# State-space layer with FFN on eight cores: the prefix's B rows by fp32 products from one fp32 copy instead of by bf16 products from three parts

## The chip, the cores and the metric

The kernel runs on all 8 cores of one Trainium2 chip, and each core runs the same program on its own data without talking to the others. The metric is the device time of one execution in microseconds (us), which is that of the slowest core. The engines are called TensorE (PE in the profile, its weight loads PEld), VectorE (DVE), ScalarE (ACT), GpSimd (POOL) and SyncE (SP).

## The reference

The reference is a state-space (Mamba) layer with a layer norm, and an FP4-quantised gated FFN with a second one. What matters here is the scan:

```
xc = silu(conv(x @ W_in) + conv_b);  ssm = xc @ W_x
B, C = ssm[..., :16], ssm[..., 16:32]
dt = softplus(ssm[..., -1:] + dt_bias);  A = -exp(A_log)
step: h = h * exp(dt * A) + (dt * xc) * B;  y = sum over states of h * C
```

The sequences are 2 x 2048 tokens with 128 features, 256 channels and 16 states.

## The kernel before

Each core owns 512 tokens of one sequence. It needs the state h that the tokens ahead of its own leave behind, so it first works through a prefix of 1536 tokens in reversed order, in which tokens that lie ahead of the sequence have B set to zero by `w_valid`. The prefix goes in two stages: stage 0 with 512 tokens (`c` = 0) and stage 1 with 1024 (`c` = 1). The own tokens are the third (`SEG`). In the prefix no scan over the states is needed: with the running sum `lag` of dt, the final state of channel p and state s is a weighted sum over tokens of exp(lag * A) * u * B, with u = dt * xc. So for each state s of a stage these steps run:

- TensorE spreads the row B[s] over all 128 partitions, by a product of a "pick" column (broadcast to 128 columns) with the array that holds B and C, into a PSUM bank (`row`, L484). Stage 0 takes one product of 512 columns for a row, stage 1 two. Two banks (or pairs of banks) alternate, so row(c, s + 2) waits until VectorE has read row(c, s).
- ScalarE computes exp(lag * A) for both halves of the channels (`weights`, L714).
- For most states GpSimd multiplies that by u (`weigh_u`, L1128 and L1133), and VectorE multiplies by the row and sums over the tokens in one instruction (`sum_half`, L955). For the states in `VEC_STATES` VectorE itself first forms u times row (`drive_step`, L937 and L941), and GpSimd does nothing.

Every engine runs its program in the order in which it is written, and the loops over s carry extra work for the next stage at fixed steps (the `AT_` constants). On TensorE, behind the row for state s + 2, in stage 0 these are the convolution of stage 1 in four pieces of two products (L408), the products `r` for its dt logits (L424) and `bc` for its B and C (L434); in stage 1 the same for the own tokens, with two products `z` (L415). VectorE does `clamp` (L899, waits for r), `softplus` (L906) and the scan `run_lag` (L918) between the sums, ScalarE SiLU, exp and log.

B and C leave PSUM in three bf16 parts, high, middle and low, stacked on 3 x 32 partitions of `bc_parts` (96 x 2048), and a row product adds the three parts by three ones in its pick column. For stage 0 VectorE and ScalarE make the parts between `clamp(0)` and the first `drive_step` (L1060, L1062, L730, L1066). For stage 1 and the own tokens ScalarE casts a part (`take_bc`, L690), TensorE subtracts it in PSUM by a product with minus the identity (`less`, L445), and ScalarE casts the rest again. The own tokens' B and C rows (`seg_rows`, L554) are made in the same way, in the 512-token scan that follows the prefix, and then come the output projection and the FFN.

Of the kernel before, what the change touches and what calls it, by code (L numbers as in the profile page):

```python
# [20 lines left out]
BF16 = mybir.dt.bfloat16  # L21
# [41 lines left out]
AT_Z = 4  # L63
AT_R = (4, 6)
AT_BC = (6, 7)
AT_LESS = (9, 9)
AT_LESS2 = (9, 11)

AT_SILU = (8, 7)
AT_DT = (11, 10)  # L70
AT_HIGH = (11, 9)
AT_MID = (12, 12)
AT_THIRD = (15, 13)

AT_CLAMP = (6, 7)
AT_SOFTPLUS = (7, 9)
# [67 lines left out]
def mamba_ffn_program(nc, x_pre, x_seg, x_rows, pack, taps, w_in_d, w_out_d, w_ffn, out):  # L144
    ctx = ExitStack()
    with ctx:
        def sb(name, shape, dt=F32):
            return ctx.enter_context(nc.sbuf_tensor(name, shape, dt))
# [4 lines left out]
        def sem(name):  # L153
            return ctx.enter_context(nc.semaphore(name))
# [29 lines left out]
        silu_z = sb("silu_z", [P, NH, T])  # L184
        pick_row = sb("pick_row", [ROWS, 2 * NS], BF16)
        neg_eye = sb("neg_eye", [(N_SPLIT - 1) * 2 * NS, 2 * NS], BF16)
        bc_rest = sb("bc_rest", [4 * NS, T])
        bc_parts = sb("bc_parts", [ROWS, ALL_T], BF16)
        dt = sb("dt", [P, NH, ALL_T])
        u = sb("u", [P, NH, ALL_T])  # L190
        lag = sb("lag", [P, NH, 1 + N_PRE_T])
# [194 lines left out]
        def _(pe):  # L386
# [48 lines left out]
                              start=half == 0, stop=half == NH - 1)  # L435
                last.then_inc(bc_done, 1)

            def less(c, part):

                if c == 1 and part == 1:  # L440
                    pe.wait_ge(neg_ready, 1)
                pe.wait_ge(bc_part, (c - 1) * (N_SPLIT - 1) + part + 1)
                taken = slice((part - 1) * 2 * NS, part * 2 * NS)
                for piece in range(PIECES[c]):
                    last = mm(piece_of(bc_bank[c], piece)[0:2 * NS], neg_eye[taken, :], bc_parts[taken, tokens(c, piece)],  # L445
                              start=False, stop=True, skip_group_check=True)
                last.then_inc(rest_done, 1)
# [22 lines left out]
            def row(c, s):  # L470

                if s == 0:
                    pe.wait_ge(bc_ready, c + 1)
                if (c, s) == (0, 0):
                    pe.wait_ge(pick_ready, 1)
                if s >= N_BROW:
                    row_read(c, s - N_BROW)
                if (c, s) == (1, 0):
                    pe.wait_ge(acc_done, sums(*last_vec(1, 0)))
                if (c, s) == (1, 1):  # L480
                    row_read(0, NS - 2)
                    row_read(0, NS - 1)
                for piece in range(PIECES[c]):
                    last = mm(piece_of(row_bank(c, s), piece), pick_row[:, s:s + 1].broadcast_to([ROWS, P]),  # L484
                              bc_parts[:, tokens(c, piece)], start=True, stop=True)
                last.then_inc(b_rep, 1)

            def turn_weights(n):
# [23 lines left out]
            for s in range(NS):  # L512
                if s + N_BROW < NS:
                    row(0, s + N_BROW)
                if s == AT_TAPS: conv(1, 0, 0, range(0, 2))
                if s == AT_TAPS + 1: conv(1, 0, 0, range(2, 4))
                if s == AT_TAPS + 2: conv(1, 0, 1, range(0, 2))
                if s == AT_TAPS + 3: conv(1, 0, 1, range(2, 4))
                if s == AT_R[0]: r(1, 0)
                if s == AT_R[0] + 1: r(1, 1)  # L520
                if s == AT_BC[0]: bc(1, 0)
                if s == AT_BC[0] + 1: bc(1, 1)
                if s == AT_LESS[0]: less(1, 1)
                if s == AT_LESS2[0]: less(1, 2)
                if s == AT_ZERO: zero_r()
                if s == NS - 2: row(1, 0)
            row(1, 1)
            for s in range(NS):
                if s + N_BROW < NS:
                    row(1, s + N_BROW)  # L530
                if s == AT_SEG_TAPS: conv(SEG, 0, 0, range(0, 2))
                if s == AT_SEG_TAPS + 1: conv(SEG, 0, 0, range(2, 4))
                if s == AT_SEG_TAPS + 2: conv(SEG, 1, 0, range(0, 2))
                if s == AT_SEG_TAPS + 3: conv(SEG, 1, 0, range(2, 4))
                if s == AT_Z:
                    z(0)
                    z(1)
                if s == AT_R[1]: r(SEG, 0)
                if s == AT_BC[1]: bc(SEG, 0)
                if s == AT_LESS[1]: less(SEG, 1)  # L540
                if s == AT_LESS2[1]: less(SEG, 2)
                if s == AT_TURN:
                    for part in range(3):
                        turn_weights(part)

            def seg_rows(s):

                for banks, first, at, read, reads, done in ((seg_b_bank, 0, s, sdrive_ready, NH, sb_rep),
                                                            (seg_c_bank, 2, NS + s, c_ready, 1, sc_rep)):
                    if s < 2:  # L550
                        row_read(N_PRE - 1, NS - N_BROW + first // 2)
                    else:
                        pe.wait_ge(read, (s - 1) * reads)
                    mm(banks[s % 2][:, :], pick_row[:, at:at + 1].broadcast_to([ROWS, P]), bc_parts[:, tokens(SEG)],  # L554
                       start=True, stop=True).then_inc(done, 1)

            def skip():
# [106 lines left out]
        def _(act):  # L664
# [19 lines left out]
            def take_bc(c, part):  # L684

                if part == 0:
                    act.wait_ge(bc_done, sum(PIECES[0:c + 1]))
                else:
                    act.wait_ge(rest_done, (c - 1) * (N_SPLIT - 1) + part)
                nc.scalar.copy(bc_parts[part * 2 * NS:(part + 1) * 2 * NS, tokens(c)],  # L690
                               bc_bank[c][0:2 * NS]).then_inc(bc_part if part < N_SPLIT - 1 else bc_ready, 1)

            def log_exp(c):

# [185 lines left out]
        def _(vec):  # L880
# [349 lines left out]
```

## Time and profile before

| | |
|---|---|
| median of 3 runs | 220.91 us (220.57 to 220.96) |
| the profiled execution | 221.78 us, span 220.0 us on core 2, the slowest |
| spans of the 8 cores | 214.1 to 220.0 us |
| busy share of the span | VectorE 84%, TensorE 66%, GpSimd 59%, ScalarE 57% |
| stage 0, stage 1, own tokens, rest | about 31 to 73, 73 to 129, 129 to 184, 184 to 220 us |

A share is a mean over stages with different limits. In the rows below, an instruction's line is that of the kernel before; a bracket at the end of a timeline row is the idle time of the engine ahead of it and what ended it. An fp32 product leaves two records in the trace, a bf16 product one, so "x4" in a row of fp32 products means two products. A product's record runs on for a while after the next one has started. PEclk is the granted clock of TensorE as a share of 2.4 GHz; 0.50 is the lower level, 1.2 GHz.

### The profile page before, as it was taken

How to read it: one execution, taken by the hardware profiler on the slowest of the kernel's cores; microseconds unless marked ns; L12 is line 12 of the kernel's file. 1: busy time of each engine (PE TensorE's matmuls, PEld its weight loads, DVE VectorE, ACT ScalarE, POOL GpSimd, SP SyncE). 2: the span in 40 equal slices, each digit the busy share in tenths (PEclk: the TensorE clock that was granted, in tenths of full speed). 3: DMA queues.
4: the chain of work that ended last, by engine and by line, in shares of the span. 5: the costliest groups of instructions: out<-in, count | busy, mean ns of one | idle time of the engine just before them, and what ended most of it. 6: DMA issues, size and time to landing. Idle time of an engine off the chain costs nothing.

```text
span 220.0 us, 1654 instructions; the slowest of 8 cores (214.1 to 220.0 us)
## 1 busy us (share of the span) xinstructions
PE 144.7 (66%) x384; PEld 55.8 (25%) x386; DVE 185.0 (84%) x336; ACT 126.3 (57%) x181; POOL 130.8 (59%) x84
## 2 busy tenths in 40 slices
PE   6198977785933299758314554957575775888761
PEld 2043332230100043211000320413122221543551
DVE  0297879718999989979798999999999999679981
ACT  2126579796499774991997848364544520045332
POOL 1000069968569999997799905766667572060024
PEclk9769999969665559975755588699999999999999
DMA  5960000000000000000000000000000000000001
GB/s 60 276 199 0 0 0 1 0 4 0 0 0 0 0 0 0 1 0 1 0 0 0 0 0 0 0 0 4 0 0 0 0 0 0 0 1 1 3 0 48
DMA packets 2698, 3.31 MB, mean 15 GB/s; under 512 B 256, under 2 KB 1920, under 8 KB 2688
## 3 DMA queue, kind: packets, MB, share of 16 engines
q1 hardware_dynamic: 2688, 3.20, 5.7%
q8 instruction: 3, 0.05, 0.1%
q14 instruction: 7, 0.06, 0.1%
HBM read 2.94 MB, written 0.26 MB: 15 GB/s over the span
## 4 chain that ended last, share of the span: by engine, by line
issue 30%; POOL 20%; PE 20%; DVE 18%; ACT 7%; DMA 3%; POOLq 0%; SPq 0%; DVEq 0%; ACTq 0%
POOL weight L1133 16%; PE kd_banks L408 9%; PE kd_banks L434 4%; DMA taps_bc<-in_taps 3%; ACT weight L714 3%; PE kd_banks L424 3%; DVE lag L982 3%; DVE kd_banks L971 3%; DVE weight L955 2%; ACT bc_parts L690 2%; PE row_banks L484 1%; POOL rstd L1153 1%; PE kd_banks L569 1%; ACT xc L678 1%; DVE row_banks L937 1%
## 5 line engine op out<-in xcount | busy, mean ns | idle before, releaser
L714 ACT ACTIVATE weight<-lag,a_neg 128x512 f32<-128x512 f32 (+1 forms) x64 | 54.5, 924 | 8.7 <-DVE weight L955 6.1
L1133 POOL TENSOR_TENSOR weight<-weight,u 128x1024 f32<-128x1024 f32 x22 | 51.1, 2359 | 2.7 <-ACT weight L714 2.5
L955 DVE SCALAR_TENSOR_TENSOR weight<-weight,row_banks 128x512 f32<-128x512 f32 (+1 forms) x54 | 46.3, 901 | 3.6 <-POOL weight L1133 2.1
L1145 POOL TENSOR_TENSOR dt<-lag,xc 128x1024 f32<-128x1024 f32 (+1 forms) x15 | 34.1, 2275 | 23.3 <-PE kd_banks L569 14.3
L484 PE MATMUL row_banks<-bc_parts,pick_row 96*128 96x512 bf16 x48 | 20.8, 510 | 33.6 <-DVE weight L955 31.0
L982 DVE TENSOR_TENSOR_SCAN lag<-weight,h,kd_banks 128x512 f32<-128x512 f32 x32 | 39.2, 1271 | 0.0
L569 PE MATMUL kd_banks<-dt,packed 128*128 128x512 f32 x64 | 31.3, 615 | 2.9 <-DVE dt L990 1.6
L1128 POOL TENSOR_TENSOR weight<-weight,u 128x1024 f32<-128x1024 f32 x12 | 27.9, 2360 | 5.5 <-ACT weight L714 5.5
L408 PE MATMUL kd_banks<-pre_t,w_conv 128*128 128x512 f32 x48 | 24.0, 646 | 5.3 <-DVE w_conv L1041 5.3
L1120 POOL TENSOR_TENSOR u<-dt,xc 128x1024 f32<-128x1024 f32 (+1 forms) x3 | 9.2, 3082 | 28.9 <-DVE dt L906 28.9
L765 ACT COPY xc<-row_banks 128x512 f32<-128x512 f32 x16 | 9.4, 585 | 23.9 <-POOL dt L1145 20.6
L554 PE MATMUL row_banks<-bc_parts,pick_row 96*128 96x512 bf16 x32 | 10.8, 422 | 17.8 <-DVE kd_banks L971 15.4
L758 ACT ACTIVATE weight<-dt,a_neg 128x512 f32<-128x512 f32 x32 | 21.2, 716 | 0.0
L971 DVE TENSOR_TENSOR kd_banks<-u,row_banks 128x512 f32<-128x512 f32 x32 | 20.4, 686 | 0.0
L484 PEld LDWEIGHTS row_banks<-bc_parts,pick_row 96*128 96x128 bf16 x48 | 3.8, 107 | 55.8 <-DVE weight L955 44.4
L569 PEld LDWEIGHTS kd_banks<-dt,packed 128*128 128x128 f32 x64 | 12.5, 198 | 16.0 <-issue 7.9
L1151 POOL TENSOR_TENSOR rstd<-mean_var,eps 128x1 f32<-128x1 f32 x8 | 1.6, 194 | 24.5 <-DVE mean_var L1008 24.5
L408 PEld LDWEIGHTS kd_banks<-pre_t,w_conv 128*128 128x128 f32 x48 | 9.7, 208 | 17.1 <-issue 11.2
L941 DVE TENSOR_TENSOR kd_banks<-u,row_banks 128x1024 f32<-128x1024 f32 x10 | 12.3, 1227 | 0.7 <-PE row_banks L484 0.5
L955 DVE SCALAR_TENSOR_TENSOR weight<-weight,kd_banks 128x1024 f32<-128x1024 f32 x10 | 12.2, 1218 | 0.5
L424 PE MATMUL kd_banks<-xc,packed 128*128 128x512 f32 x16 | 10.1, 765 | 2.9 <-ACT xc L678 2.9
L899 DVE TENSOR_SCALAR dt<-kd_banks,packed 128x512 f32<-128x512 f32 (+1 forms) x6 | 5.3, 923 | 6.1 <-PE kd_banks L424 6.1
(126 smaller groups left out, 206.8 us busy)
## 6 DMA issues: line engine op xcount, KB each, us to landing
gate<-in_w_ffn SPq DMA_DIRECT2D x1, 560.0 KB, 7.3
taps_bc<-in_taps SPq DMA_DIRECT2D x2, 256.0 KB, 7.8
pre_t<-in_x_pre SPq DMA_DIRECT2D x1, 512.0 KB, 7.8
pre_t<-in_x_pre SPq DMA_DIRECT2D x1, 257.5 KB, 7.8
seg_t<-in_x_seg SPq DMA_DIRECT2D x1, 257.5 KB, 6.8
x_res<-in_x_rows SPq DMA_DIRECT2D x1, 256.0 KB, 8.1
out<-out_rows SPq DMA_DIRECT2D x4, 64.0 KB, 1.6
packed<-in_pack SPq DMA_DIRECT2D x1, 133.5 KB, 8.2
```

The costliest lines, as they stand in the source:

```text
L408: last = mm(piece_of(conv_bank[c][half], piece), w_conv[:, tap, half * P:(half + 1) * P], moving, start=tap == 0, stop=tap == NTAP - 1)
L424: last = mm(piece_of(r_bank[c], piece), w_x[:, half, 2 * NS:2 * NS + 1].broadcast_to([P, P]), xc[:, half, tokens(c, piece)], start=half == ...
L484: last = mm(piece_of(row_bank(c, s), piece), pick_row[:, s:s + 1].broadcast_to([ROWS, P]), bc_parts[:, tokens(c, piece)], start=True, stop ...
L569: mm(y_bank[half][:, :], ident, prod_at(s, half), start=False, stop=s == NS - 1).then_inc(summed, 1)
L714: fn(weight_at(c, s, half), lag[:, half, tokens(c)], ACT.Exp, scale=a_neg[:, half, s:s + 1]).then_inc(w_ready, 1)
L758: fn(weight_at(SEG, s, half), dt[:, half, tokens(SEG)], ACT.Exp, scale=a_neg[:, half, s:s + 1]).then_inc(w_ready, 1)
L955: V.scalar_tensor_tensor(w, w, 1.0, by, ALU.mult, ALU.mult, accum_out=acc[:, c, half, s:s + 1]).then_inc(acc_done, 1)
L971: V.tensor_tensor(d_bank[half], u[:, half, tokens(SEG)], seg_b_bank[s % 2], ALU.mult).then_inc(sdrive_ready, 1)
L982: V.tensor_tensor_scan(h_at(s, half), weight_at(SEG, s, half), d_bank[half], h0[:, half, s:s + 1], ALU.mult, ALU.add).then_inc(h_ready, 1)
L1128: G.tensor_tensor(w, w, u[:, :, tokens(c)], ALU.mult).then_inc(z_weighted, 1)
L1133: G.tensor_tensor(w, w, u[:, half, tokens(c)], ALU.mult).then_inc(z_weighted, 1)
L1145: G.tensor_tensor(prod_at(s, at), h_at(s, at), row, ALU.mult).then_inc(prod_ready, 1)
```

## The change

In the prefix, B and C are copied once from PSUM to `bc_pre` (32 x 1536, fp32): for stage 0 by VectorE, for stage 1 by ScalarE (`keep_bc`). The row products of the prefix take the fp32 pick columns from `packed` and the 32 rows of `bc_pre`. The own tokens keep the three parts, in a `bc_parts` of 96 x 512.

```diff
-        bc_rest = sb("bc_rest", [4 * NS, T])
-        bc_parts = sb("bc_parts", [ROWS, ALL_T], BF16)
+        bc_pre = sb("bc_pre", [2 * NS, N_PRE_T])
+        bc_parts = sb("bc_parts", [ROWS, T], BF16)
...
                 if s == 0:
                     pe.wait_ge(bc_ready, c + 1)
-                if (c, s) == (0, 0):
-                    pe.wait_ge(pick_ready, 1)
...
                 for piece in range(PIECES[c]):
-                    last = mm(piece_of(row_bank(c, s), piece), pick_row[:, s:s + 1].broadcast_to([ROWS, P]),
-                              bc_parts[:, tokens(c, piece)], start=True, stop=True)
+                    last = mm(piece_of(row_bank(c, s), piece), pick[0:2 * NS, s:s + 1].broadcast_to([2 * NS, P]),
+                              bc_pre[:, tokens(c, piece)], start=True, stop=True)
                 last.then_inc(b_rep, 1)
...
-                if s == AT_LESS[0]: less(1, 1)
-                if s == AT_LESS2[0]: less(1, 2)
...
+            def keep_bc():
+
+                act.wait_ge(bc_done, sum(PIECES[0:2]))
+                nc.scalar.copy(bc_pre[:, tokens(1)], bc_bank[1][0:2 * NS]).then_inc(bc_ready, 1)
...
-            act.wait_ge(bc_high, 1)
-            nc.scalar.copy(bc_parts[2 * NS:4 * NS, tokens(0)], bc_rest[2 * NS:4 * NS, 0:LEN[0]]).then_inc(bc_mid, 1)
...
-                    if s == AT_HIGH[c]: take_bc(n, 0)
-                    if s == AT_MID[c]: take_bc(n, 1)
-                    if s == AT_THIRD[c]: take_bc(n, 2)
+                    if (c, s) == (0, AT_HIGH[0]): keep_bc()
+                    if (c, s) == (1, AT_HIGH[1]): take_bc(0)
+                    if (c, s) == (1, AT_MID): take_bc(1)
+                    if (c, s) == (1, AT_THIRD): take_bc(2)
...
-            high, mid, low = (bc_parts[n * 2 * NS:(n + 1) * 2 * NS, tokens(0)] for n in range(N_SPLIT))
-            rest = bc_rest[2 * NS:4 * NS, 0:LEN[0]]
             vec.wait_ge(bc_done, 1)
-            V.tensor_copy(high, k_bank[1][0:2 * NS, 0:LEN[0]]).then_inc(bc_part, 1)
-            vec.wait_ge(bc_part, 1)
-            V.tensor_tensor(rest, k_bank[1][0:2 * NS, 0:LEN[0]], high, ALU.subtract).then_inc(bc_high, 1)
+            V.tensor_copy(bc_pre[:, tokens(0)], bc_bank[0][0:2 * NS, :]).then_inc(bc_ready, 1)
             softplus(0)
             run_lag(0)
-            vec.wait_ge(bc_mid, 1)
-            V.tensor_tensor(low, rest, mid, ALU.subtract).then_inc(bc_ready, 1)
```

On TensorE, from the second r product of stage 1 on (an `x4` counts products here, not records), the order before:

```order
L424 MATMUL kd_banks<-xc,packed 128x512 x2
L484 MATMUL row_banks<-bc_parts,pick_row 128x512
L434 MATMUL kd_banks<-xc,w_valid 32x512 x2
L484 MATMUL row_banks<-bc_parts,pick_row 128x512
L434 MATMUL kd_banks<-xc,w_valid 32x512 x2
L484 MATMUL row_banks<-bc_parts,pick_row 128x512
L460 MATMUL kd_banks<-zeros 128x512 x2
L484 MATMUL row_banks<-bc_parts,pick_row 128x512
L445 MATMUL kd_banks<-bc_parts,neg_eye 32x512 x4
L484 MATMUL row_banks<-bc_parts,pick_row 128x512 x10
```

and with the change:

```order
L422 MATMUL kd_banks<-xc,packed 128x512 x2
L478 MATMUL row_banks<-bc_pre,packed 128x512
L432 MATMUL kd_banks<-xc,w_valid 32x512 x2
L478 MATMUL row_banks<-bc_pre,packed 128x512
L432 MATMUL kd_banks<-xc,w_valid 32x512 x2
L478 MATMUL row_banks<-bc_pre,packed 128x512
L456 MATMUL kd_banks<-zeros 128x512 x2
L478 MATMUL row_banks<-bc_pre,packed 128x512 x11
```

The rows stand at the same places; the four products of `less` between row(0,11) and row(0,12) are gone, and the next eleven products are all rows.

On ScalarE, around the casts of stage 1's B and C, the order before:

```order
L701 ACTIVATE dt<-dt 128x1024 x2
L690 CAST bc_parts<-kd_banks 32x1024
L714 ACTIVATE weight<-lag,a_neg 128x512 x2
L690 CAST bc_parts<-kd_banks 32x1024
L714 ACTIVATE weight<-lag,a_neg 128x512 x6
L690 CAST bc_parts<-kd_banks 32x1024
L714 ACTIVATE weight<-lag,a_neg 128x1024 x16
```

and with the change:

```order
L700 ACTIVATE dt<-dt 128x1024 x2
L681 COPY bc_pre<-kd_banks 32x1024
L713 ACTIVATE weight<-lag,a_neg 128x512 x8
L713 ACTIVATE weight<-lag,a_neg 128x1024 x16
```

Of three casts with weights of stage 0 between them, one copy at the place of the first is left.

## Rows read from the trace of the kernel before

**Rows 1.** Chain of waits, row(0,0): start us, us, engine, tile, line
```profile
31.28 0.23 PE row_banks L484
```

**Rows 2.** TensorE's timeline, stage 0: start us, us, instructions, [idle before, its releaser]
```profile
32.82 0.39 PE L484 MATMUL row_banks<-bc_parts,pick_row 96*128 96x512 bf16 x1 [1.11 <-DVE row_banks L937]
...
35.45 0.39 PE L484 MATMUL row_banks<-bc_parts,pick_row 96*128 96x512 bf16 x1 [0.53 <-DVE weight L955]
...
38.38 0.39 PE L484 MATMUL row_banks<-bc_parts,pick_row 96*128 96x512 bf16 x1 [0.81 <-DVE weight L955]
38.60 1.88 PE L408 MATMUL kd_banks<-pre_t,w_conv 128*128 128x512 f32 x4
40.32 0.38 PE L484 MATMUL row_banks<-bc_parts,pick_row 96*128 96x512 bf16 x1
...
44.63 3.04 PE L424 MATMUL kd_banks<-xc,packed 128*128 128x512 f32 x4 [1.99 <-ACT xc L678]
```

**Rows 3.** VectorE's timeline, stage 0: the clamp
```profile
50.28 2.48 DVE L899 TENSOR_SCALAR dt<-kd_banks,packed 128x1024 f32<-128x1024 f32 x2 [5.66 <-PE kd_banks L424]
```

**Rows 4.** VectorE's timeline, stage 1
```profile
82.11 1.23 DVE L941 TENSOR_TENSOR kd_banks<-u,row_banks 128x1024 f32<-128x1024 f32 x1 [0.52 <-PE row_banks L484]
83.25 1.21 DVE L955 SCALAR_TENSOR_TENSOR weight<-weight,row_banks 128x1024 f32<-128x1024 f32 x1
...
96.31 1.22 DVE L955 SCALAR_TENSOR_TENSOR weight<-weight,row_banks 128x1024 f32<-128x1024 f32 x1 [1.08 <-POOL weight L1133]
```

**Rows 5.** TensorE's timeline, end of stage 0 and stage 1
```profile
68.02 1.03 PE L484 MATMUL row_banks<-bc_parts,pick_row 96*128 96x512 bf16 x2 [4.26 <-DVE weight L955]
...
76.77 1.03 PE L484 MATMUL row_banks<-bc_parts,pick_row 96*128 96x512 bf16 x2 [2.79 <-DVE weight L955]
77.60 3.62 PE L408 MATMUL kd_banks<-seg_t,w_conv 128*128 128x512 f32 x4
81.01 1.06 PE L484 MATMUL row_banks<-bc_parts,pick_row 96*128 96x512 bf16 x2
...
100.89 3.15 PE L434 MATMUL kd_banks<-xc,packed 128*32 128x512 f32 x4
```

**Rows 6.** Instructions on tile bc_parts: duration ns min/median/max, first and last start
```profile
L690 ACT CAST bc_parts<-kd_banks x6: 573/788/1002, 59.0 to 117.2; 32x1024 bf16<-32x1024 f32 x3, 32x512 bf16<-32x512 f32 x3
...
L1062 DVE TENSOR_TENSOR bc_rest<-kd_banks,bc_parts x1: 679/679/679, 25.0 to 25.0; 32x512 f32<-32x512 f32 x1
```

**Rows 7.** GpSimd's timeline: its last three products of stage 0
```profile
63.76 6.98 POOL L1128 TENSOR_TENSOR weight<-weight,u 128x1024 f32<-128x1024 f32 x3 [1.67 <-ACT weight L714]
```

**Rows 8.** Stretch, length, busy us (PE, PEld, DVE, ACT, POOL), PEclk: core 2, core 3
```profile
42.00:50.00 8.00, 6.01 (x11) 2.17 (x10) 1.61 (x6) 7.19 (x9) 6.15 (x4) 0.79 0.01 3
...
42.00:50.00 8.00, 5.97 (x14) 1.99 (x14) 4.02 (x6) 7.62 (x11) 6.14 (x4) 1.00 0.01 3
```

**Rows 9.** The same view in stretches of 2 us, core 2
```profile
64.00:66.00 2.00, 0.00 (x0) 0.00 (x0) 2.00 (x2) 2.00 (x4) 2.00 (x1) 0.50 0.00 0
...
104.00:106.00 2.00, 0.58 (x3) 0.09 (x2) 2.00 (x5) 1.92 (x3) 0.15 (x1) 1.00 0.00 0
```

**Rows 10.** VectorE's timeline, stage 0: state 12's halves
```profile
67.88 0.68 DVE L955 SCALAR_TENSOR_TENSOR weight<-weight,row_banks 128x512 f32<-128x512 f32 x1
...
69.09 0.68 DVE L955 SCALAR_TENSOR_TENSOR weight<-weight,row_banks 128x512 f32<-128x512 f32 x1
```

**Rows 11.** TensorE's weight loads, stage 0
```profile
33.48 0.19 PEld L408 LDWEIGHTS kd_banks<-pre_t,w_conv 128*128 128x128 f32 x1 [0.24 <-issue]
...
35.45 0.10 PEld L484 LDWEIGHTS row_banks<-bc_parts,pick_row 96*128 96x128 bf16 x1 [1.35 <-DVE weight L955]
```

**Rows 12.** Busy us by engine and granted clock, by stage, core 2
```profile
24.00:31.00 7.00, 7.00 (x17) 3.04 (x17) 5.82 (x7) 4.38 (x8) 2.36 (x1) 1.00 0.00 0
...
73.00:97.00 24.00, 17.75 (x39) 6.77 (x40) 21.87 (x33) 17.82 (x19) 24.00 (x12) 0.78 0.00 0
...
129.00:184.00 55.00, 38.02 (x91) 14.10 (x91) 54.97 (x66) 27.72 (x45) 33.97 (x15) 0.94 0.00 0
```

More of the change, by code:

```diff
@@ L65 @@
 AT_BC = (6, 7)
-AT_LESS = (9, 9)
-AT_LESS2 = (9, 11)
+AT_LESS = 9
+AT_LESS2 = 11
 AT_SILU = (8, 7)
@@ L71 @@
 AT_HIGH = (11, 9)
-AT_MID = (12, 12)
-AT_THIRD = (15, 13)
+AT_MID = 12
+AT_THIRD = 13
 AT_CLAMP = (6, 7)
@@ L311, in mamba_ffn_program @@
         bc_part = sem("bc_part")
-        bc_high = sem("bc_high")
-        bc_mid = sem("bc_mid")
         bc_ready = sem("bc_ready")
@@ L436, in bc, with less @@
                 last.then_inc(bc_done, 1)
-            def less(c, part):
-                if c == 1 and part == 1:
+            def less(part):
+                if part == 1:
                     pe.wait_ge(neg_ready, 1)
-                pe.wait_ge(bc_part, (c - 1) * (N_SPLIT - 1) + part + 1)
+                pe.wait_ge(bc_part, part)
                 taken = slice((part - 1) * 2 * NS, part * 2 * NS)
[L444 to L447, printed above, removed]
+                mm(bc_bank[SEG][0:2 * NS], neg_eye[taken, :], bc_parts[taken, :],
+                   start=False, stop=True, skip_group_check=True).then_inc(rest_done, 1)
             def row_read(c, s):
@@ L539, in _ @@
                 if s == AT_BC[1]: bc(SEG, 0)
-                if s == AT_LESS[1]: less(SEG, 1)
-                if s == AT_LESS2[1]: less(SEG, 2)
+                if s == AT_LESS: less(1)
+                if s == AT_LESS2: less(2)
                 if s == AT_TURN:
@@ L549, in seg_rows @@
                                                             (seg_c_bank, 2, NS + s, c_ready, 1, sc_rep)):
+                    if s == 0 and first == 0:
+                        pe.wait_ge(pick_ready, 1)
                     if s < 2:
@@ L553, in seg_rows @@
                         pe.wait_ge(read, (s - 1) * reads)
-                    mm(banks[s % 2][:, :], pick_row[:, at:at + 1].broadcast_to([ROWS, P]), bc_parts[:, tokens(SEG)],
+                    mm(banks[s % 2][:, :], pick_row[:, at:at + 1].broadcast_to([ROWS, P]), bc_parts[:, :],
                        start=True, stop=True).then_inc(done, 1)
@@ L682, in silu_of_z, with take_bc @@
                 fn(silu_z[:, half], d_bank[half], ACT.Silu).then_inc(z_ready, 1)
-            def take_bc(c, part):
+            def keep_bc():
+                act.wait_ge(bc_done, sum(PIECES[0:2]))
+                nc.scalar.copy(bc_pre[:, tokens(1)], bc_bank[1][0:2 * NS]).then_inc(bc_ready, 1)
+            def take_bc(part):
                 if part == 0:
-                    act.wait_ge(bc_done, sum(PIECES[0:c + 1]))
+                    act.wait_ge(bc_done, sum(PIECES))
                 else:
-                    act.wait_ge(rest_done, (c - 1) * (N_SPLIT - 1) + part)
-                nc.scalar.copy(bc_parts[part * 2 * NS:(part + 1) * 2 * NS, tokens(c)],
-                               bc_bank[c][0:2 * NS]).then_inc(bc_part if part < N_SPLIT - 1 else bc_ready, 1)
+                    act.wait_ge(rest_done, part)
+                nc.scalar.copy(bc_parts[part * 2 * NS:(part + 1) * 2 * NS, :],
+                               bc_bank[SEG][0:2 * NS]).then_inc(bc_part if part < N_SPLIT - 1 else bc_ready, 1)
             def log_exp(c):
```

## Prediction

> **What bounds the kernel now.** I read the chain of waits first, then each engine's timeline for the two prefix stages, then the granted clock by windows. Stage 0 is the first 512 prefix tokens (about 31 to 73 us), stage 1 the other 1024 (73 to 129 us); row(c, s) is the product that spreads B row s of stage c, one 512-column product in stage 0 and two in stage 1. The chain enters stage 0 through TensorE: row(0,0) runs as soon as the convolution ahead of it ends, and VectorE starts when that row lands [rows 1]. From then on TensorE works in program order, and between the rows stand the convolution pieces of stage 1, then the products r, whose result VectorE's clamp awaits for 5.66 us [rows 2, 3]. So until the clamp at 50.28 us TensorE is on the path. After it VectorE has no idle left in stage 0; in stage 1 it waits up to state 7 for little more than 0.52 us for a row and 1.08 us for GpSimd [rows 4], so a row that is late by more than their slack is paid for.
>
> **What the change does to each price.** A bf16 row holds TensorE for 0.22 us at full clock (38.38 to 38.60); two fp32 convolution products hold it for 1.72 us (38.60 to 40.32), so 0.86 each [rows 2]. The fp32 row has the same 512 columns, so I price it at 0.86: 0.64 more. At half clock the same reading gives 0.42 against 1.71 (76.77 to 77.60 for two bf16 rows, 77.60 to 81.01 for two fp32 products), 1.29 more [rows 5]. No row shows fp32 on 32 partitions; the bounds are 0.22, the row's own price now, and 0.86. I take 0.86, the row nearest in type and columns. There are 48 such products, 31 us more work at full clock on an engine that is busy for 66% of the span.
>
> What goes: VectorE's subtraction and its second cast at the start, 0.68 each, ScalarE's cast there, two of ScalarE's three casts for stage 1, 1.00 each, and four of the six small products that subtract the parts [rows 6]. I cost all of these at nothing. VectorE's two are covered by the convolution that ends at 31.28 us, ahead of row(0,0) [rows 1]. ScalarE's two let GpSimd start its last three products of stage 0 up to 1.67 us sooner [rows 7], but VectorE, full there, is no sooner. If VectorE had slack, 1.67 us would be the gain.
>
> **The sum, from row(0,0) on.**
> *A, to the end of the convolution pieces.* Row(0,0) lands 0.64 later, and with it the drive of state 0, row(0,2), which waits for that drive, and row(0,3) behind it. Row(0,3) adds 0.64 before the next drive, row(0,4) waits for the sums behind that drive and adds 0.64 before its convolution piece, row(0,5) adds 0.64 before the last piece. Row(0,1) and row(0,2) fit into waits of 1.11 and 0.53 us [rows 2]. So the last piece ends 4 x 0.64 = 2.56 us later, at 44.82 instead of 42.26 (40.32 + 0.22 + 1.72).
> *B, r and the clamp.* Row(0,7) stands between the two r products: +0.64. But TensorE's idle time ahead of r shrinks, because row(0,6) now fills 0.64 of it. On this core r ran at half clock for a while after that idle (0.79 granted over 42 to 50 us), as on three others; four of the eight cores kept full clock, core 3 among them (1.00) [rows 8]. From r's start to the clamp it took 5.65 us here; at full clock the four products, the row and some 0.3 us of latencies are 4 x 0.86 + 0.22 + 0.3 = 3.96, so 1.69 less. I take full clock: 0.64 - 1.69 = -1.05. With half clock it would be +1.3.
> *C, the rest of stage 0.* At full clock nothing is late. But the lag scan leaves TensorE idle for 4.26 us ahead of row(0,13) [rows 5], the clock is at half from then on (0.50 at 64 to 66 us) [rows 9], and now the rows after it come at half clock: 1.71 each. VectorE does a state in 1.21 us (67.88 to 69.09) [rows 10]. Row(0,13), released when state 11 ends, lands 1.9 us later and is wanted 1.2 us later: 0.7 late. Rows 14 and 15 are late by another 0.5 each (1.71 - 1.21). Row(1,0) lies behind them with 3.4 us at half clock or 1.7 at full: 0.3 to 2.0 late. That is 2.0 to 3.7; I take 2.8. The lower bound is 0 (the clock stays full).
> *D, stage 1 to state 7.* Row(1,2) is released when state 0 ends (S). At full clock: row 1.72, convolution 1.72, row(1,3) 1.72, landing at S + 5.35. VectorE does three operations of state 1 and one of state 2, 1.15 each (82.11 to 83.25 is one, start to start) [rows 4], and wants it at S + 4.6: 0.75 late. From the release of row(1,5) to the drive of state 8, VectorE has eight of these, 9.2 us; TensorE first ends a convolution piece (row 4 and the piece take 3.44 from the release of row 4, and row 5 is released 2.3 after row 4, so 1.1 is left) and then runs row 5, a piece, row 6, the two z products, row 7 and row 8, six blocks of 1.72, so 1.1 + 10.3 + 0.2 = 11.6: 2.4 late. From 3.15 go the 1.6 that VectorE waits there now [rows 4]: +1.55. Ahead of row(1,2) TensorE idles 2.79 us now [rows 5]; an idle of 1.99 us ahead of r [rows 2] cost four of eight cores their clock, so row(1,2) and its piece may run at half, up to 3.4 more. I take half of that, 1.6: D is +3.2, from 1.6 to 5.
> *E, the rest of stage 1.* The B and C product of the own tokens ran at half clock for 3.15 us behind a row at 0.83 [rows 5]; denser work should hold the clock: 1.72 + 1.72, a gain of 0.5. Row(1,14) comes 0.8 late for its drive. +0.3, from -0.5 to +2 (half clock, with four rows late by 0.5 each).
> *F, weight loads.* A row that waits for VectorE must first load its weights. The fp32 load takes 0.19 us, the bf16 load 0.10 [rows 11]: +0.1 on three such rows that lie on the path, +0.3. The Trainium skill (TensorE: Matmul & The Clock Gate, LDWEIGHTS) prices a load by its columns, about 107 ns for 128; by that F would be about 0 and the sum 7.8. This trace has the fp32 load at 190 ns, so the measurement decides.
>
> Sum: 2.56 - 1.05 + 2.8 + 3.2 + 0.3 + 0.3 = 8.1 us. After 129 us nothing changes but line numbers: VectorE is then busy for 54.97 of 55 us [rows 12] and the own tokens' rows stay bf16. The profiled execution took 221.78 us with a span of 220.0, 0.87 above the median of 220.91; its span would become 228.1. Against the median I predict **229.0 us**.
>
> **Rivals.**
> 1. *The clock stays full.* The fp32 rows fill TensorE's gaps so well that C is 0 and D is 1.6: 2.56 - 1.05 + 0 + 1.6 + 0.3 + 0.3 = 3.7, so 224.6. For it: core 3 and three others kept 1.00 through the idle ahead of r. Against it: the lag scan's idle, twice as long.
> 2. *The clock does not rise in stage 1.* If products on 32 partitions do not bring the clock up, the 22.3 us of D (13 blocks of 1.72) become 44.6, 21.6 more than the 23 us that this stretch takes now, so with A, B, C and E some 28 us: 249. For it: now, with thin bf16 rows, TensorE runs at half clock from 68 to 81 us [rows 5]. Against it: the B and C product, whose output is 32 rows, ran from 100.89 us [rows 5] and the clock was back at 1.00 at 104 us [rows 9].
> 3. *Dense work on all cores lowers the clock.* With all eight cores dense in D, the granted clock could be held at about 0.8, as the mean of 73 to 97 us is now (0.78) [rows 12]; then 22.3 becomes 28.6, 6.3 more, less the 1.6 already counted: 233.7. Against it: from 24 to 31 us TensorE is dense on this core and the clock is 1.00 [rows 12]. The Trainium skill (TensorE: Matmul & The Clock Gate, Part 1) says that a die is held at 13/16 once three of its cores run dense products; no row here shows it.
> 4. *Faster.* If an fp32 product on 32 partitions cost no more than half of 0.86, say 0.43, A would be 0.85, row(0,7) 0.21, C 0 and D about -1.2 (the waits of 1.6 mostly gone), so with the clock kept in B (-1.69): 0.85 + 0.21 - 1.69 - 1.2 - 0.5 = -2.3, 218.6. It decides at a row of about 0.5 us at full clock. Against it: no fp32 product of 512 columns here takes under 0.86.
>
> **Chances and range.** Forecast 0.68, rival 1 0.15, rival 2 0.05, rival 3 0.05, rival 4 0.04, and 0.03 that gains and losses cancel. The range: low is rival 1 with F at 0, 224.3; high is the forecast with r at half clock (+2.4), C at 3.7 (+0.9) and D at 5 (+1.8): 13.2, so 234.1. Over 0.2%, about what a measurement can tell from no change: faster 0.04, same 0.03, slower 0.93.
>
> **What would show it.** Row products as pairs of records, 0.86 us per product at full clock, and TensorE's busy time up by some 30 us; VectorE's clamp about 1.5 us later (51.8); TensorE waited for by VectorE at rows 13 to 15 of stage 0 and at rows 3 and 6 to 8 of stage 1; a granted clock near 1.00 over most of 83 to 105 us; ScalarE's copies of B gone from the chain; the own tokens' stage as long as now (about 55 us). Wrong would be: a row product under 0.5 us, VectorE waiting for GpSimd instead of TensorE in stage 1, or a granted clock of 0.50 throughout stage 1.

## The result, and the profile after

The changed kernel takes 253.57 us (median of 4 runs, 251.63 to 263.38), against 220.94 us (4 runs, 220.57 to 222.32) for the kernel before in the same session: a ratio of 1.145, 95% interval 1.130 to 1.161. Medians and ranges here and below take in every execution, while the ratios leave out those that fell into a slower state of the chip (two of the four of the change, 252.08 and 263.38 us). The execution profiled below took 255.06 us, with a span of 253.2 us on core 2, so its rows stand beside those of core 2 before. The direction is the forecast's; the loss is four times as large, and the time lies above the range.

First the page: engines (busy us, share of the span, instructions), the clock granted in 40 slices, the chain that ended last, and three groups (line, engine, operation, tiles, count | busy, mean ns of one | idle before, releaser).

```profile
PE 200.7 (79%) x430; PEld 75.1 (30%) x430; DVE 184.7 (73%) x334; ACT 124.2 (49%) x178; POOL 130.8 (52%) x84
...
PEclk9589979999655555589555555597999999999997
...
PE 50%; issue 24%; DVE 16%; ACT 3%; DMA 3%; POOL 2%; SPq 0%; POOLq 0%; DVEq 0%; ACTq 0%
...
L478 PE MATMUL row_banks<-bc_pre,packed 32*128 32x512 f32 x96 | 73.6, 907 | 15.1 <-DVE weight L953 14.5
L953 DVE SCALAR_TENSOR_TENSOR weight<-weight,row_banks 128x512 f32<-128x512 f32 (+1 forms) x54 | 46.7, 903 | 16.4 <-PE row_banks L478 15.9
...
L939 DVE TENSOR_TENSOR kd_banks<-u,row_banks 128x1024 f32<-128x1024 f32 x10 | 12.3, 1229 | 13.1 <-PE row_banks L478 12.9
```

TensorE is half of the chain. VectorE, at 84% before, is at 73%, and waits for rows alone for 15.9 us ahead of its sums and 12.9 us ahead of its drives. The clock stands at half over slices 12 to 17 and 20 to 26 (about 70 to 108 and 120 to 165 us).

The granted clock by stage (stretch, length, busy us of PE, PEld, DVE, ACT, POOL, then PEclk), core 2 after, answers to [rows 9, 12]:

```profile
73.00:97.00 24.00, 21.55 (x25) 7.32 (x24) 12.83 (x26) 10.27 (x10) 18.16 (x9) 0.50 0.00 0
97.00:106.00 9.00, 9.00 (x11) 2.64 (x10) 6.15 (x9) 3.67 (x4) 4.61 (x3) 0.50 0.00 0
106.00:129.00 23.00, 23.00 (x36) 7.49 (x35) 14.04 (x22) 10.12 (x11) 10.00 (x5) 0.72 0.00 1
```

From 73 to 106 us TensorE is busy for 30.55 of 33 us and gets half of the clock. Before, with idle time between thin rows, the same core was granted 0.78 in the first of these stretches [rows 12]. Of 106 to 129 us the part from about 110 to 120 had full clock. Core 2 is the slowest core and the extreme one: over 97 to 106 us the other seven were granted 0.78 to 0.86. But over 73 to 129 us all eight lie between 0.59 and 0.71, and over 129 to 163 us between 0.50 and 0.60.

TensorE's timeline after (start us, us, instructions, [idle before, its releaser]; an fp32 product is two records, so x4 is two products), answering to [rows 2, 5]:

```profile
34.20 3.27 PE L406 MATMUL kd_banks<-pre_t,w_conv 128*128 128x512 f32 x4
...
41.41 1.12 PE L478 MATMUL row_banks<-bc_pre,packed 32*128 32x512 f32 x2 [0.61 <-DVE weight L953]
42.46 1.99 PE L406 MATMUL kd_banks<-pre_t,w_conv 128*128 128x512 f32 x4
44.38 1.12 PE L478 MATMUL row_banks<-bc_pre,packed 32*128 32x512 f32 x2
...
49.62 1.98 PE L422 MATMUL kd_banks<-xc,packed 128*128 128x512 f32 x4 [1.16 <-ACT xc L672]
...
90.86 3.78 PE L406 MATMUL kd_banks<-seg_t,w_conv 128*128 128x512 f32 x4
94.58 3.78 PE L478 MATMUL row_banks<-bc_pre,packed 32*128 32x512 f32 x4
98.28 3.78 PE L406 MATMUL kd_banks<-seg_t,w_conv 128*128 128x512 f32 x4
...
113.44 1.98 PE L478 MATMUL row_banks<-bc_pre,packed 32*128 32x512 f32 x4
115.34 1.99 PE L413 MATMUL kd_banks<-seg_t,w_in 128*128 128x512 f32 x4
```

Read from start to start, two things show. In stage 0, at full clock, a row holds TensorE for 1.05 us (41.41 to 42.46) and a convolution piece for 1.92 (42.46 to 44.38), where 0.86 and 1.72 were expected: about 0.2 more at each switch. In stage 1 a pair of rows and a piece take 3.70 and 3.72 each; at half clock a piece alone took 3.41 before [rows 5], at full clock 1.72 [rows 2].

TensorE's weight loads after, behind the row at 41.41 and behind the piece at 42.46, show where the 0.2 comes from:

```profile
42.46 0.30 PEld L406 LDWEIGHTS kd_banks<-pre_t,w_conv 128*128 128x128 f32 x2 [0.76 <-issue]
...
44.38 0.29 PEld L478 LDWEIGHTS row_banks<-bc_pre,packed 32*128 32x128 f32 x2 [0.76 <-issue]
```

The piece's first load starts at 42.46, when the row's product is over, and not during it; the next row's load starts at 44.38, when the piece is over.

VectorE's timeline after, answering to [rows 3, 4]:

```profile
54.61 2.48 DVE L897 TENSOR_SCALAR dt<-kd_banks,packed 128x1024 f32<-128x1024 f32 x2 [4.80 <-PE kd_banks L422]
...
81.33 1.22 DVE L953 SCALAR_TENSOR_TENSOR weight<-weight,row_banks 128x1024 f32<-128x1024 f32 x1 [2.11 <-PE row_banks L478]
...
98.39 1.23 DVE L939 TENSOR_TENSOR kd_banks<-u,row_banks 128x1024 f32<-128x1024 f32 x1 [6.19 <-PE row_banks L478]
...
121.72 1.23 DVE L939 TENSOR_TENSOR kd_banks<-u,row_banks 128x1024 f32<-128x1024 f32 x1 [1.22 <-PE row_banks L478]
...
162.82 1.29 DVE L969 TENSOR_TENSOR kd_banks<-u,row_banks 128x512 f32<-128x512 f32 x2 [0.52 <-PE row_banks L548]
```

These are the clamp, the sum of stage 1's state 0, the drives of its states 3 and 8, and the own tokens' first drive. In VectorE's timeline before, the last two stood here:

```profile
97.46 1.23 DVE L941 TENSOR_TENSOR kd_banks<-u,row_banks 128x1024 f32<-128x1024 f32 x1
...
129.34 1.29 DVE L971 TENSOR_TENSOR kd_banks<-u,row_banks 128x512 f32<-128x512 f32 x2
```

The own tokens' first drive came at 129.34 us before and comes 33.48 later; the span grew by 33.2. So all of the loss lies in the two prefix stages.

### The profile page after: what moved, and what is told of

The parts are those of the page before. It is cut to its first block, busy times and chain, and to the rows that moved or that the text cites. A ratio compares the mean times of both kernels' runs of the same rounds, so it can differ in the third digit from the quotient of the medians.

```text
span 253.2 us, 1738 instructions; the slowest of 8 cores (244.5 to 253.2 us)
## 1 busy us (share of the span) xinstructions
PE 200.7 (79%) x430; PEld 75.1 (30%) x430; DVE 184.7 (73%) x334; ACT 124.2 (49%) x178; POOL 130.8 (52%) x84
## 4 chain that ended last, share of the span: by engine, by line
PE 50%; issue 24%; DVE 16%; ACT 3%; DMA 3%; POOL 2%; SPq 0%; POOLq 0%; DVEq 0%; ACTq 0%
PE row_banks L478 25%; PE kd_banks L406 14%; PE kd_banks L422 4%; DMA pre_t<-in_x_pre 3%; DVE lag L980 3%; DVE weight L953 2%; PE kd_banks L432 2%; DVE kd_banks L969 2%; DVE row_banks L935 1%; ACT weight L756 1%; POOL rstd L1145 1%; PE kd_banks L563 1%; ACT xc L672 1%; DVE q_n L864 1%; PE kd_banks L491 1%
## 5 line engine op out<-in xcount | busy, mean ns | idle before, releaser
L478 PE MATMUL row_banks<-bc_pre,packed 32*128 32x512 f32 x96 | 73.6, 907 | 15.1 <-DVE weight L953 14.5
L953 DVE SCALAR_TENSOR_TENSOR weight<-weight,row_banks 128x512 f32<-128x512 f32 (+1 forms) x54 | 46.7, 903 | 16.4 <-PE row_banks L478 15.9
L478 PEld LDWEIGHTS row_banks<-bc_pre,packed 32*128 32x128 f32 x96 | 23.4, 269 | 61.9 <-issue 32.1
L406 PE MATMUL kd_banks<-pre_t,w_conv 128*128 128x512 f32 x48 | 25.8, 686 | 4.9 <-DMA pre_t<-in_x_pre 4.9
L548 PE MATMUL row_banks<-bc_parts,pick_row 96*128 96x512 bf16 x32 | 10.8, 430 | 16.4 <-DVE kd_banks L969 16.4
L939 DVE TENSOR_TENSOR kd_banks<-u,row_banks 128x1024 f32<-128x1024 f32 x10 | 12.3, 1229 | 13.1 <-PE row_banks L478 12.9
L406 PE MATMUL kd_banks<-seg_t,w_conv 128*128 128x512 f32 x16 | 13.3, 980 | 0.0
L672 ACT ACTIVATE xc<-kd_banks,packed 128x512 f32<-128x512 f32 (+1 forms) x6 | 4.9, 828 | 16.4 <-PE kd_banks L406 16.4
```

The source lines that it names most:

```text
L406: last = mm(piece_of(conv_bank[c][half], piece), w_conv[:, tap, half * P:(half + 1) * P], moving, start=tap == 0, stop=tap == NTAP - 1)
L478: last = mm(piece_of(row_bank(c, s), piece), pick[0:2 * NS, s:s + 1].broadcast_to([2 * NS, P]), bc_pre[:, tokens(c, piece)], start=True, s ...
L939: V.tensor_tensor(drive_wide, u[:, half, tokens(c)], row_bank(c, s), ALU.mult).then_inc(drive_done, 1)
L953: V.scalar_tensor_tensor(w, w, 1.0, by, ALU.mult, ALU.mult, accum_out=acc[:, c, half, s:s + 1]).then_inc(acc_done, 1)
```

## The experiments

The changed row differs from the row that the forecast was priced by [rows 2] in one thing that no row of before showed with fp32: it contracts 32 partitions. The rows with B, C and zeros on more partitions compute the same products. Theory 1: the partitions that a product contracts set what it costs TensorE (its switches and its clock). Theory 2: the fp32 work as such does. Theory 3: the values in it do.

| run | time us (runs) | against before, 95% |
|---|---|---|
| the change, 32 partitions | 253.57 (251.63 to 263.38, 4) | 1.145 (1.130 to 1.161) |
| e5_rows64 | 243.4 (242.03 to 244.77, 2) | 1.100 (1.092 to 1.108) |
| e6_rows96 | 234.29 (234.12 to 234.47, 2) | 1.059 (1.053 to 1.065) |
| e1_rows128 | 228.87 (228.66 to 229.34, 4) | 1.032 (1.027 to 1.038) |
| e2_copies128 | 229.73 (228.89 to 230.39, 4) | 1.035 (1.028 to 1.041) |
| e7_stage1_32 | 247.44 (247.13 to 248.26, 4) | 1.119 (1.114 to 1.124) |
| e4_stage0 | 232.28 (230.73 to 234.67, 4) | 1.045 (1.037 to 1.053) |
| e3_bf16_32 | 222.65 (221.35 to 224.78, 10) | 1.004 (1.001 to 1.007) |
| v1_filled | 218.64 (218.03 to 219.03, 6) | 0.988 (0.985 to 0.992) |

The kernel before had a median of 221.25 us beside the first four kernels that ran (e1 to e4) and 221.03 beside the other four. Rows and clocks of a run are those of its slowest core, unless another is named.

### The same fp32 rows on 128 partitions (e1_rows128)

```diff
-        bc_pre = sb("bc_pre", [2 * NS, N_PRE_T])
+        bc_pre = sb("bc_pre", [128, N_PRE_T])
...
+            G.memset(bc_pre[:, :], 0.0).then_inc(pre_zeroed, 1)
...
-                    ... pick[0:2 * NS, s:s + 1].broadcast_to([2 * NS, P])
+                    ... pick[0:128, s:s + 1].broadcast_to([128, P])
```

The two copies write partitions 0 to 31 behind that memset; the other 96 hold zeros.

> The changed kernel with its fp32 B copy on 128 partitions, rows 32 to 127 zero, so that a row product contracts 128 partitions. Theory 1 (the number of partitions): products on 32 partitions neither bring TensorE's clock up nor let the next product's weights load beside them. Then here the clock is near 1.00 over most of stage 1, a convolution piece between rows takes 1.72 us again instead of 1.92, a row 0.86 instead of 1.05, and the time is what the prediction summed for 0.86 us per row: 229 us (224 to 234). Theory 2 (the fp32 work itself, 31 us more of it): clock and time as in the changed kernel, 250 to 255 us.

Measured: 228.87 us. TensorE's timeline, then its loads over the same place:

```profile
38.99 1.13 PE L479 MATMUL row_banks<-bc_pre,packed 128*128 128x512 f32 x2 [0.81 <-DVE weight L955]
39.96 1.88 PE L407 MATMUL kd_banks<-pre_t,w_conv 128*128 128x512 f32 x4
41.67 1.02 PE L479 MATMUL row_banks<-bc_pre,packed 128*128 128x512 f32 x2
42.53 1.88 PE L407 MATMUL kd_banks<-pre_t,w_conv 128*128 128x512 f32 x4
44.25 1.02 PE L479 MATMUL row_banks<-bc_pre,packed 128*128 128x512 f32 x2
46.62 1.98 PE L423 MATMUL kd_banks<-xc,packed 128*128 128x512 f32 x4 [1.35 <-ACT xc L673]
```

```profile
42.10 0.19 PEld L407 LDWEIGHTS kd_banks<-pre_t,w_conv 128*128 128x128 f32 x1 [0.24 <-issue]
```

A row is 0.86 us (41.67 to 42.53) and a piece 1.72 (42.53 to 44.25), and the piece's load at 42.10 runs inside the row. VectorE's timeline and the clock by stage of the same run:

```profile
51.22 2.48 DVE L899 TENSOR_SCALAR dt<-kd_banks,packed 128x1024 f32<-128x1024 f32 x2 [4.61 <-PE kd_banks L423]
...
76.52 1.22 DVE L955 SCALAR_TENSOR_TENSOR weight<-weight,row_banks 128x1024 f32<-128x1024 f32 x1 [0.68 <-PE row_banks L479]
...
87.80 1.23 DVE L941 TENSOR_TENSOR kd_banks<-u,row_banks 128x1024 f32<-128x1024 f32 x1 [2.33 <-PE row_banks L479]
...
104.25 1.23 DVE L941 TENSOR_TENSOR kd_banks<-u,row_banks 128x1024 f32<-128x1024 f32 x1 [0.49 <-PE row_banks L479]
...
136.00 1.29 DVE L971 TENSOR_TENSOR kd_banks<-u,row_banks 128x512 f32<-128x512 f32 x2
```

```profile
73.00:97.00 24.00, 20.81 (x42) 8.46 (x41) 19.77 (x33) 13.41 (x13) 21.05 (x10) 0.89 0.00 0
97.00:106.00 9.00, 8.93 (x21) 3.60 (x19) 6.81 (x12) 7.44 (x10) 3.81 (x2) 1.00 0.00 0
```

So fp32 rows as such cost 7.6 us against before, and 24.7 us of the change's loss go when the same rows contract 128 partitions instead of 32. TensorE is busy for 20.81 of the 24 us from 73 on, less than after (21.55), and is granted 0.89 where it was granted 0.50. Four of e1's eight cores had 1.00 in this stretch, and none less than 0.89.

### Copies instead of zeros (e2_copies128)

```diff
+        pick_q = sb("pick_q", [P, 2 * NS])
+            V.tensor_scalar(pick_q[:, :], pick, 0.25, None, ALU.mult)
...
-                    ... pick[0:2 * NS, s:s + 1].broadcast_to([2 * NS, P])
+                    ... pick_q[:, s:s + 1].broadcast_to([P, P])
```

The B and C products write four copies of their 32 rows (weights repeated four times), and a row adds a quarter of each.

> As e1_rows128, but the 96 further partitions hold copies of B and C instead of zeros, and the pick columns are quarters: four times the data for the same rows. Theory 1: as e1_rows128, 229 us (224 to 234), within 1 us of it. Theory 3 (it is the data that counts for the clock, not the partitions): e1_rows128 stays near 253 us and only this one falls to about 229. Theory 2: both near 253.

Measured: 229.73 us, and its interval overlaps that of e1. The clock was 0.87 over 73 to 97 us and 1.00 over 97 to 106. Zeros or values make no difference that these runs show.

### 64 and 96 partitions (e5_rows64, e6_rows96)

The edit is that of e1 with 64 or 96 in place of 128.

> As e1_rows128 with 64 partitions (32 to 63 zero). Theory 1 has two parts, the weight load that waits at a switch and the clock; this run asks where each ends. If only a product on the full height of the array lets the next load go beside it, the load waits here too and a convolution piece between rows takes 1.92 us; if two quarters do, 1.72. If the clock goes with the number of partitions by degrees, stage 1 is at a mean granted clock between 0.60 and 0.85 and the time 235 to 248 us; if 64 count as much as 128 it is 229 to 232, if as little as 32 it is 250 or more.

> As e1_rows128 with 96 partitions. The kernel before had its bf16 rows on 96 partitions, and there the convolution's load went beside them: so no load waits at a switch here, a convolution piece takes 1.72 us. The clock as with 128: 228 to 231 us. If the clock wants all 128, up to 240.

Measured, in two executions each: 243.4 and 234.29 us. TensorE's timeline with 64 (the view ends inside the last piece), then with 96:

```profile
42.46 1.99 PE L407 MATMUL kd_banks<-pre_t,w_conv 128*128 128x512 f32 x4
44.37 1.12 PE L479 MATMUL row_banks<-bc_pre,packed 64*128 64x512 f32 x2
45.42 1.12 PE L407 MATMUL kd_banks<-pre_t,w_conv 128*128 128x512 f32 x2
```

```profile
41.59 1.02 PE L479 MATMUL row_banks<-bc_pre,packed 96*128 96x512 f32 x2
42.45 1.88 PE L407 MATMUL kd_banks<-pre_t,w_conv 128*128 128x512 f32 x4
44.17 1.02 PE L479 MATMUL row_banks<-bc_pre,packed 96*128 96x512 f32 x2
```

And their clock by stage, 64, then 96:

```profile
73.00:97.00 24.00, 21.55 (x26) 7.17 (x24) 12.83 (x26) 10.27 (x10) 18.16 (x9) 0.52 0.00 0
97.00:106.00 9.00, 8.46 (x19) 3.08 (x19) 8.64 (x13) 4.82 (x5) 5.79 (x4) 1.00 0.00 0
```

```profile
73.00:97.00 24.00, 20.81 (x34) 8.32 (x33) 16.46 (x27) 10.28 (x10) 17.60 (x8) 0.74 0.00 0
```

The two effects part here. With 64 partitions the switches cost what they cost with 32 (row 1.05, piece 1.91), yet the time is 10.2 us shorter, and the clock comes back earlier: over 97 to 106 us all eight cores have 0.94 to 1.00, where the change has 0.50 to 0.86. With 96 no load waits (0.86 and 1.72), yet the time is 5.4 us longer than with 128, with 0.74 instead of 0.89 over 73 to 97 us; the clock was expected to be that of 128 partitions and the time 228 to 231 us, up to 240 if not, and both came out between. So the wait of the load ends between 64 and 96 partitions, while the clock rises step by step with the partitions. A single core can mislead here, so this is the granted clock of all eight cores, lowest to highest:

| partitions | 73 to 97 us | 97 to 106 us | 73 to 129 us |
|---|---|---|---|
| 32 (the change) | 0.50 to 0.57 | 0.50 to 0.86 | 0.59 to 0.71 |
| 64 | 0.50 to 0.65 | 0.94 to 1.00 | 0.71 to 0.77 |
| 96 | 0.71 to 0.94 | 1.00 | 0.84 to 0.90 |
| 128, zeros | 0.89 to 1.00 | 1.00 | 0.90 to 0.97 |
| 128, copies | 0.87 to 1.00 | 1.00 | 0.88 to 0.97 |

The stretches are fixed times, so each run is at a somewhat different place of its program in them; over 73 to 129 us all are in stage 1 for most of the time.

### One stage at a time (e7_stage1_32, e4_stage0)

e7 is e1 with 32 partitions in stage 1:

```diff
+                    rows = P if c == 0 else 2 * NS
-                    ... pick[0:128, s:s + 1].broadcast_to([128, P])
+                    ... pick[0:rows, s:s + 1].broadcast_to([rows, P])
```

e4 is the kernel before with the changed row in stage 0 alone; stage 1 and the own tokens go by parts:

```diff
-                    last = mm(..., pick_row[:, s:s + 1].broadcast_to([ROWS, P]), ...
+                    by, of = (pick[0:2 * NS], bc_pre) if c == 0 else (pick_row, bc_parts)
+                    last = mm(..., by[:, s:s + 1].broadcast_to([by.shape[0], P]), ...
```

> Rows by fp32 on 128 partitions (96 of them zero) in stage 0, on 32 in stage 1: the complement of e4_stage0. The changed kernel lost 33 us, e1_rows128 8, e4_stage0 11 in stage 0. If the losses of the two stages add up, the 32 partitions of stage 1 cost the rest: stage 0 as in e1_rows128 (about 4 us), stage 1 some 20 more, 242 to 250 us. If stage 1's clock is low only because it comes low out of stage 0, it rises here as in e1_rows128: 229 to 233.

> The change in stage 0 alone: one product of 512 columns a row there by fp32 on 32 partitions, stage 1 and the own tokens by parts as before. In the changed kernel the lag scan starts 4.3 us later than before and stage 0 ends some 6 us later. If the loss is made stage by stage, this one takes 225 to 228 us and the other 26 or so come from stage 1. If the loss were mostly from the start (a lower clock that lasts from stage 0 on), it would be above 235.

Measured: 247.44 and 232.28 us. From e1 to e7, 32 partitions in stage 1 alone cost 18.6 us, with a clock of 0.61, 0.70 and 0.64 over 73 to 97, 97 to 106 and 106 to 129 us. From e7 to the change, those of stage 0 cost 6.1 more. This split holds for the slowest core alone: e7's cores lie far apart (spans of 233.4 to 245.3 us; over 97 to 106 us six had 0.93 to 1.00, one 0.70 and one 0.50), and by the middle of the eight spans (224.6, 237.6 and 248.5 us in e1, e7 and the change) it is 13.0 and 10.9. So part of what the change loses in stage 1 may come out of its stage 0; the runs don't separate that. e4 gave 11.0 us over before, well above what was expected: that was read from core 2 of the change, which had one convolution piece of stage 0 at half clock. e4's slowest core, 7, had three (span 231.2 us), its core 0 one (224.5). TensorE's timeline of core 7:

```profile
32.47 3.11 PE L408 MATMUL kd_banks<-pre_t,w_conv 128*128 128x512 f32 x4
...
37.51 3.78 PE L408 MATMUL kd_banks<-pre_t,w_conv 128*128 128x512 f32 x4
...
43.22 3.77 PE L408 MATMUL kd_banks<-pre_t,w_conv 128*128 128x512 f32 x4
```

With thin rows between the pieces, how long the clock stays at half in stage 0 differs from core to core, and the slowest core sets the time. e4 therefore gives no clean price for stage 0 alone.

### bf16 rows on 32 partitions (e3_bf16_32)

```diff
-                    ... pick_row[:, s:s + 1].broadcast_to([ROWS, P]), bc_parts[:, tokens(c, piece)]
+                    ... pick_row[0:2 * NS, s:s + 1].broadcast_to([2 * NS, P]), bc_parts[0:2 * NS, tokens(c, piece)]
```

> The kernel before, with row products of the prefix that read the 32 partitions of the high bf16 part alone (the middle and low parts are made but not added, so B is less exact). Theory 1: no fp32 row here, but each switch between a product on 32 and one on 128 partitions costs about 0.2 us, and the clock is at half for longer than before: 223 to 228 us, a convolution piece at full clock takes 1.9 us. Theory 2: nothing slows, 220 to 221.5 us, a piece takes 1.72.

Measured: 222.65 us, 0.4% over before. TensorE's timeline:

```profile
38.42 0.38 PE L484 MATMUL row_banks<-bc_parts,pick_row 32*128 32x512 bf16 x1 [0.61 <-DVE weight L955]
38.74 1.99 PE L408 MATMUL kd_banks<-pre_t,w_conv 128*128 128x512 f32 x4
40.66 0.39 PE L484 MATMUL row_banks<-bc_parts,pick_row 32*128 32x512 bf16 x1
```

A bf16 row takes 0.32 (38.42 to 38.74) instead of 0.22, a piece 1.92 (38.74 to 40.66) instead of 1.72 [rows 2]. The price of a switch is there with bf16 too, so fp32 is not its cause. The time lies between what the theories gave, 223 to 228 and 220 to 221.5 us: bf16 rows are short, so most of the cost may fall into slack, but no run shows that.

### Zero products ahead of what ran at half clock (v1_filled)

From the kernel before, with its own helper for products of zeros:

```diff
+                if s == 7: stay_warm(piece_of(bc_bank[1], 1), 10)
...
-                if s == AT_R[0]: r(1, 0)
+                if s == AT_R[0]:
+                    pe.wait_ge(xc_ready, NH + 1)
+                    stay_warm(piece_of(r_bank[1], 0), 4)
+                    r(1, 0)
...
+                if s == 7: stay_warm(bc_bank[SEG], 6)
```

> The kernel before (rows from three bf16 parts) with zero products of 512 columns in three of TensorE's idle times: 4 ahead of r of stage 1, 10 ahead of row(0,9), 6 ahead of row(1,9), none of them long enough to be waited for. If idle time is what costs the clock, r runs at full clock on every core (1.7 us less to the clamp on the cores that lost it), and the B and C products of stage 1 and of the own tokens take 1.72 us instead of 3.4 and 3.15: 217.5 to 220 us. If the products only delay what is behind them: 221 to 222.

Measured: 218.64 us, 1.2% under before (0.988, 0.985 to 0.992). TensorE's timeline:

```profile
43.65 0.81 PE L460 MATMUL kd_banks<-zeros 128*128 128x512 bf16 x3 [1.22 <-ACT xc L683]
44.43 1.98 PE L424 MATMUL kd_banks<-xc,packed 128*128 128x512 f32 x4
...
98.76 1.90 PE L434 MATMUL kd_banks<-xc,packed 128*32 128x512 f32 x4
```

The first r of stage 1 takes 1.98 instead of 3.04 [rows 2] and the own tokens' B and C product 1.90 instead of 3.15 [rows 5]. Over 42 to 50 us all eight cores were granted 1.00, against 0.79 to 0.82 on four of them before. VectorE's clamp comes at 48.38 us instead of 50.28 [rows 3]; counted from row(0,0) it is 1.7 us earlier. The three places were filled together, so the runs don't tell what each is worth. This version beats both kernels, and it keeps the three bf16 parts.

## Why the prediction was wrong

The table takes VectorE's points from the start of row(0,0) on TensorE (31.12 us before, where [rows 1] has the end of the wait at 31.28; 30.37 in e1, 30.71 after; that start also moves with the core and the run). The points before are 50.28, 73.17, 97.46 and 129.34 us. Each entry is how much later a point came than before; the forecast's entries are the running sum without F.

| up to | forecast | e1, 128 partitions | the change, 32 |
|---|---|---|---|
| clamp (A, B) | +1.5 | +1.7 | +4.7 |
| sum of state 0 of stage 1 (C) | +4.3 | +4.1 | +8.6 |
| drive of state 8 (D) | +7.5 | +7.5 | +24.7 |
| own tokens' first drive (E) | +7.8 | +7.4 | +33.9 |

**The price of a row failed, and with it the full clock that D and E assumed.** The step was "I take 0.86, the row nearest in type and columns", beside "No row shows fp32 on 32 partitions" and an upper bound of 0.86. That row contracts 128 partitions. With 128 the forecast's own sum comes out: 228.87 against 229.0, and each of its stages within 0.5 us. With 32, the row costs more than its own time: it delays the loads around it, and it leaves the clock at half for most of the work around it. The bound was no bound, since it priced the row alone and not its neighbours.

**A and B** had the right path and sizes: in e1 r to the clamp took 4.60 us (46.62 to 51.22), which is the 3.96 of the text plus its 0.64. After, r kept full clock too (1.98 at 49.62), but one convolution piece ran at half clock (34.20 to 37.41, 1.3 longer), and the other 1.7 us of the 3.0 between the two columns are the size of nine switches of 0.2.

**C** was forecast at 2.8; it took 2.4 in e1 and 3.8 after. VectorE waited at rows 13 to 15 as said, for 0.9, 0.4 and 0.5 us in both; the difference is row(1,0), for which it waited 0.68 us in e1 and 2.11 after.

**D and E** hold most of the error: D took 16.1 us after instead of 3.2, E 9.2 instead of 0.3. Both assumed full clock, but for the 1.6 us in D. In e1 D took 3.4, with 2.33 us of waiting at row 3 (forecast 2.35), and E was -0.1. That D came so close is in part luck: its 1.6 for the clock was half of a possible 3.4, and in e1 core 2 lost 1.8 there (row(1,2) and its piece took 2.54 and 2.69 us from 80.65 on, instead of 1.72 each), while four other cores kept full clock. After, a block that costs 1.72 us in e1 costs 3.71. Of these 2.0 us the clock is 1.69 (3.41 instead of 1.72) and the switch 0.30. So at half clock some 85% of what a block lost is clock, an estimate from these rows; from 110 to 120 us, at full clock, a block lost by its switches alone.

**F** was right where it shows: in e1 a row that had waited for VectorE took 0.97 us (38.99 to 39.96), one in the stream 0.86.

**The rest.** No gain of the removed casts shows, as costed, and the own tokens' part kept its length. Rival 1 and rival 4 did not come, nor did rival 3: in stretches of 2 us the clock of e1 stands at 0.50 or 1.00 over stage 1, but for those in which it changes. **Rival 2 came** in the main, with a chance of 0.05 that was far too low. Its 249 us left out the switches, and by the sum's own sizes for A, B, C and E its 28 us would be 26.2. What the text held against it does not bear on it: the B and C product has 32 output rows but contracts 128 partitions, and the contracted side is the one that these runs show to count. "A granted clock of 0.50 throughout stage 1" had been named as the sign of being wrong; on core 2, but for about 110 to 120 us, it is what the profile shows, and the other cores had full clock for part of 97 to 106 us as well.

The Trainium skill (TensorE: Matmul & The Clock Gate, Why this matters for your kernels) says that a single product over 32 partitions takes the same time as one over 128. By that the price of 0.86 would hold. The trace agrees for the product alone and not for its surroundings: two rows in succession take 1.90 us at full clock after (113.44 to 115.34 on TensorE), that is 0.86 and 1.05 for the one behind which the weights of the next full product load.

Not settled: what the chip counts when it grants the clock. The runs show that the partitions contracted move it, with the order of the work, the number of products and their columns left alone, and that the wait of the loads alone does not explain it (64 partitions against 32, 96 against 128); they do not show why.

## What to carry to other kernels

The row by which a product is priced must match it in the partitions that it contracts, not only in type and columns. Where no row of the trace does, the doubt is less about the product's own time than about TensorE's clock for everything around it. If a thin product must stand between full ones, try padding its contraction to 128 partitions, with zeros if nothing better is at hand: here that took back 24.7 of 32.6 us, though the kernel before was still 7.6 us faster. And where full products run at half clock behind idle time, products of zeros in that idle time are worth a try (here 1.2%, from three places together).

## What the runs showed of the hardware

- With fp32 rows over 32 partitions among full products, TensorE was granted 0.50 over 97 to 106 us on the slowest core while busy for 9.00 of 9.00 us, and 0.78 to 0.86 on the others. With the same rows over 128 partitions it was granted 1.00 on all eight cores, busy for 8.26 to 8.93 us.
- The effect has degrees: 32, 64, 96 and 128 partitions gave 0.59 to 0.71, 0.71 to 0.77, 0.84 to 0.90 and 0.90 to 0.97 over 73 to 129 us. Copies of the data in place of the zeros made no difference (0.88 to 0.97).
- In these traces a weight load ran beside the product ahead of it where both contracted 128 partitions, or one 96 and the other 128, and waited for its end where products of 32 or 64 partitions met those of 128: about 0.2 us a switch at full clock (1.05 instead of 0.86 and 1.92 instead of 1.72). The Trainium skill (TensorE: Matmul & The Clock Gate, Part 3) says that a load overlaps running products only when the row groups differ. The traces do not agree: e1's load at 42.10 ran beside a product over the same 128 partitions, and with 32 and 64 partitions the loads for 128 waited, so the measurement decides.
- r ran at full clock (1.98 us at 44.43) behind bf16 products of zeros, four by the program and three in its row of the trace.
